# Order of the first loads, scans and casts at the head of an eight-core audio tower

## The edit

SyncE no longer asks for the token bias; ScalarE asks for it in its own queue, ahead of its fill of kp. VectorE scans backward first, then forward over the first 250 tokens and over the remaining 500 as two scans. TensorE takes the backward scan's product first, and waits for the last piece of the forward scan ahead of part 1. The earliest time of "prepare" in the scheduler goes from 10.0 to 13.0, so that GpSimd's list has the first root ahead of the cast of the causal tile.

```diff
-FROM = {"scan": 4.7, "prepare": 10.0, "picks": 110.0, "b2": 90.0, "bias1": 60.0, "rhs": 170.0, "w2": 30.0}
+FROM = {"scan": 4.7, "prepare": 13.0, "picks": 110.0, "b2": 90.0, "bias1": 60.0, "rhs": 170.0, "w2": 30.0}
@@ SyncE
                 for name, dst, src in (("x", xin, x), ("first", w_first[:], first),
-                                       ("b_tok", b_tok[:], b_tok_in.partition_broadcast(128)),
                                        ("wqvk", w_qvk[:].rearrange("p c n -> p (c n)"), wqvk_in),
@@ TensorE, tok
                 if p == 0:
                     pe.wait_ge(s_load["first"], 16)
-                for n, way in enumerate((fwd, bwd)):
+                if p == 1:
+                    pe.wait_ge(s_scan, 3)
+                for n, way in enumerate((bwd, fwd)):
                     if p == 0:
                         pe.wait_ge(s_scan, n + 1)
@@ ScalarE, load
+                act.dma_start(b_tok[:], b_tok_in.partition_broadcast(128)).then_inc(s_load["b_tok"], 16)
 
                 act.wait_ge(s_const, 1)
@@ VectorE, scan
-                v.tensor_scalar(fwd[:, 0:1], xin[:, 0:1], 1.0 / ALPHA, None, ALU.mult)
                 v.tensor_scalar(bwd[:, T - 1:T], xin[:, T - 1:T], 1.0 / ALPHA, None, ALU.mult).then_inc(s_ends, 1)
+                v.tensor_scalar(fwd[:, 0:1], xin[:, 0:1], 1.0 / ALPHA, None, ALU.mult).then_inc(s_ends, 1)
                 dve.wait_ge(s_ends, 1)
-                factor = decay[:].broadcast_to([128, T - 1])
-                v.tensor_tensor_scan(fwd[:, 1:T], factor, xin[:, 1:T], fwd[:, 0:1], ALU.mult, ALU.add).then_inc(s_scan, 1)
-                v.tensor_tensor_scan(bwd[:, 0:T - 1][:, ::-1], factor, xin[:, 0:T - 1][:, ::-1],
+                v.tensor_tensor_scan(bwd[:, 0:T - 1][:, ::-1], decay[:].broadcast_to([128, T - 1]), xin[:, 0:T - 1][:, ::-1],
                                      bwd[:, T - 1:T], ALU.mult, ALU.add).then_inc(s_scan, 1)
+                dve.wait_ge(s_ends, 2)
+                v.tensor_tensor_scan(fwd[:, 1:TP], decay[:].broadcast_to([128, TP - 1]), xin[:, 1:TP],
+                                     fwd[:, 0:1], ALU.mult, ALU.add).then_inc(s_scan, 1)
+                dve.wait_ge(s_scan, 2)
+                v.tensor_tensor_scan(fwd[:, TP:T], decay[:].broadcast_to([128, T - TP]), xin[:, TP:T],
+                                     fwd[:, TP - 1:TP], ALU.mult, ALU.add).then_inc(s_scan, 1)
```

## The computation

```python
def _ewma_scan(xt):                       # along the 750 tokens
    def step(carry, xi):
        carry = ALPHA * xi + (1.0 - ALPHA) * carry
        return (carry, carry)
...
fwd = _ewma_scan(xt)
bwd = _ewma_scan(xt[::-1])[::-1]
ewma = jnp.moveaxis((fwd + bwd) * 0.5, 0, 1)
h = jnp.einsum('btc,dc->btd', ewma, W) + b        # b: the token bias
h = h + _L0_attn_ref(_layernorm(h), Wqvk, Wo)     # causal, 16 heads
h = h + _L0_ffn_ref(_layernorm(h), ...)           # top-1 of 8 experts
h = h + _L1_attn_ref(_layernorm(h), Wqkv, Wo)     # rotary, causal
h = h + _L1_ffn_ref(_layernorm(h), rhs)           # int8 product
```

## Where the time went without the edit

| | |
|---|---|
| median of 3 timed runs | 302.24 us (302.09 to 304.01) |
| profiled execution, slowest core (core 2) | span 301.2 us |
| spans of the 8 cores | 295.6 to 301.2 us (core 7: 299.7, core 4: 296.2) |
| TensorE busy, share of the span | 270.8 us, 90% |
| VectorE | 226.9 us, 75% |
| ScalarE | 191.0 us, 63% |
| GpSimd | 68.3 us, 23% |

### One profiled run, no edit

The page is one execution under the profiler, slowest core; times in us unless marked ns, Lnnn a source line. Parts: engine busy times, 40 slices in busy tenths (PEclk is TensorE's granted clock), DMA queues, the critical chain, the costliest instruction groups (busy, mean ns, idle before and its releaser), DMA issues. The chain is left out here.

```text
span 301.2 us, 6589 instructions; the slowest of 8 cores (295.6 to 301.2 us)
## 1 busy us (share of the span) xinstructions
PE 270.8 (90%) x2434; PEld 186.1 (62%) x2434; DVE 226.9 (75%) x686; ACT 191.0 (63%) x329; POOL 68.3 (23%) x127
## 2 busy tenths in 40 slices
PE   8777999989999999998979799799997999999942
PEld 4536986667655576566846598665765766666421
DVE  5637768988879999800589699698982998895685
ACT  8657576677756736769056664691874778875711
POOL 9441003313211112500146100340020111220220
PEclk9979999999999999999997999999998999999985
DMA  7300494891000000000000005600353000000011
GB/s 100 107 0 2 140 226 118 182 332 41 2 3 0 3 4 0 4 0 0 2 1 0 0 2 152 156 2 0 106 131 77 2 0 3 2 8 28 1 32 39
DMA packets 10737, 15.15 MB, mean 50 GB/s; under 512 B 1378, under 2 KB 8528, under 8 KB 10704
## 3 DMA queue, kind: packets, MB, share of 16 engines
q1 hardware_dynamic: 10596, 14.69, 18.7%
q10 hardware_dynamic: 108, 0.02, 0.0%
HBM read 10.84 MB, written 3.84 MB: 49 GB/s over the span
## 5 line engine op out<-in xcount | busy, mean ns | idle before, releaser
L1246 ACT ACTIVATE probs<-st 125x500 f32<-125x500 f32 x168 | 91.2, 586 | 39.0 <-PE st L964 35.9
L1546 DVE CUSTOM_DVE_ANT_0 bank<-bank,causal 125x500 f32<-125x500 f32 (+1 forms) x128 | 76.6, 629 | 8.4 <-PE bank L933 7.8
L933 PE MATMUL bank<-kp,qp 96*125 96x250 bf16 (+1 forms) x384 | 69.1, 270 | 2.8 <-DMA kp<-spread 1.7
L964 PE MATMUL st<-qp,kp 99*125 99x250 bf16 (+1 forms) x384 | 60.0, 264 | 3.0 <-ACT probs L1246 2.3
L1411 POOL TENSOR_SCALAR_AFFINE_SELECT probs<-probs 125x500 f32<-125x500 f32 x48 | 30.8, 645 | 134.2 <-ACT probs L1246 134.1
L933 PEld LDWEIGHTS bank<-kp,qp 96*125 96x125 bf16 x384 | 43.3, 137 | 25.9 <-issue 10.9
L982 PE MATMUL acc<-probs,va 125*17 125x250 f32 (+1 forms) x768 | 52.8, 353 | 0.1
L1549 DVE TENSOR_REDUCE mx<-bank 125x1 f32<-125x250 f32 (+2 forms) x88 | 41.7, 484 | 8.9 <-PE bank L933 5.0
L964 PEld LDWEIGHTS st<-qp,kp 99*125 99x125 bf16 x384 | 39.1, 137 | 14.4 <-ACT probs L1246 11.4
L1193 ACT ACTIVATE qp<-bank 3x1000 bf16<-3x1000 bf16 (+1 forms) x28 | 27.4, 994 | 9.0 <-PE bank L1169 6.8
L1193 ACT ACTIVATE xt<-bank 128x500 f32<-128x500 f32 (+4 forms) x24 | 12.8, 533 | 22.1 <-PE bank L851 12.2
(11 more groups left out here) (187 smaller groups left out, 400.7 us busy)
## 6 DMA issues: line engine op xcount, KB each, us to landing
spread<-parts SPq DMA_DIRECT2D x8, 375.0 KB, 5.4
qp<-spread SPq DMA_DIRECT2D x24, 125.0 KB, 3.1
kp<-spread SPq DMA_DIRECT2D x24, 125.0 KB, 3.4
w<-in_w SPq DMA_DIRECT2D x2, 512.0 KB, 8.3
w_qvk<-in_wqvk SPq DMA_DIRECT2D x1, 768.0 KB, 9.3
w_qkv<-in_wqkv SPq DMA_DIRECT2D x1, 768.0 KB, 9.9
w_o<-in_wo SPq DMA_DIRECT2D x2, 256.0 KB, 8.9
misc<-in_misc SPq DMA_DIRECT2D x1, 506.0 KB, 5.7
```

What stands on the lines that cost most here:

```text
L933: last = mm(o[0:TB, j * n + k:j * n + k + w], qp[0:KROWS, p, h0 + j, i % BP * TB:(i % BP + 1) * TB], kp[layer][0:KROWS, (k0 + k) // TP, h0 ...
L964: last = mm(st[n % SBANKS][0:TB, j * nq:(j + 1) * nq], kp[layer][:, kb // BP, h, kb % BP * TB:(kb % BP + 1) * TB], qp[:, p, h, TP - nq:TP] ...
L1246: nc.scalar.activation(probs[:, chunk % RING, half * 500:(half + 1) * 500], st[n % SBANKS][0:TB, 0:500], ACT.Exp, scale=scale).then_inc(s_ ...
L1546: ins = v.tensor_tensor_reduce(o[0:TB, 0:n], o[0:TB, 0:n], causal[:, SPLIT * TB - n:SPLIT * TB], 1.0, NEG, ALU.add, ALU.max, to)
```

## Measured

Slower: a run takes 1.5% more time than it did.

The changed kernel took 306.05 us, median of 4 runs (304.50 to 308.52), against 302.16 us for the kernel before beside it: a ratio of 1.0148, with the interval 1.0102 to 1.0194. By that interval 3.1 to 5.9 us were lost, where 1.5 us were forecast as won, and the time lies outside the range of 299.0 to 302.2 us.

The account below looks back on a forecast made before the run. The first 16 us were taken as bound by a chain of single steps, not throughput. Core 2 wins 2.2 us less 0.3, net 1.9; others nearer 1; so about 1.5 us gained: 300.8 us, range 299.0 to 302.2.

Parts of the forecast that it names:

- The step that failed: Head of the kernel: the bias now competes with the input that starts the scans, costing an estimated 0.3 us.
- Asked for earlier, the bias comes earlier: Core 2's first add: bias asked for about 1 us earlier in another queue, there by about 8.4; 1.2 us won.
- The shorter forward scan wins 0.6 us: Scans before the first products: 249 of 749 columns take 0.58 us, add at 8.4 instead of 8.99 on core 4.
- The root ahead of the cast wins 1.0 us on core 2: GpSimd after the moments: root no longer waits from 11.39 to 12.36 behind the causal tile's cast; 1.0 us won.
- nearer 1 us on cores like core 4: Net gain at the head on cores where the add waits for the product, against 1.9 us on core 2.
- ScalarE's fill, 0.4 us later, just fits: Fill ends about 0.4 us after 12.29, in time for the transposes' copy, which moves from 14.97 to 12.8.
- No other order moves: Scheduler's lists: the new earliest time moves only the cast in GpSimd's list; no size given.
- Later stages pass the shift on: After the head: stages keeping 90% of TensorE busy pass the gain on, some of it lost in their own waits.
- The rival that was named: Head and later stages: bias delays input by a microsecond, later stages meet transfers worse; about 303.5 us, no separate chance given.

## Looking back

### Why the prediction was wrong

**The main cause.** The forecast was 300.8 us, 1.5 us faster; the kernel took 306.05 against 302.16 us. Moving the token bias from SyncE's queue, where it stood behind the input, to ScalarE's, where it is read beside the input, makes the input land 7.1 us after its issue in place of 3.6, the mean of eight cores. The whole kernel hangs behind that landing. With the bias moved alone the kernel took 304.59 us against 300.67 (ratio 1.0104, interval 1.0050 to 1.0159; the two medians are 1.3% apart, inside it), and the input landed after 6.9 us. With the bias alone put back, and all the rest of the change kept, the input landed after 3.6 us again, and the one execution in which every core kept its usual clock took 299.16 us.

**The step that failed** priced the competition of bias and input at 0.3 us, an estimate without a working. It measured 3.5 us. Bytes alone would have said more: 375 KB landed in 3.0 us, so 128 KB ahead of or among them make about 1.0 us (an estimate). And bytes are not all. The bias is one row of 1 KB read 128 times, and such reads are slow: in one and the same queue it landed 6.2 us after its issue from one row and 4.2 us from 128 copies, and in ScalarE's queue the copies brought the input back from 7.1 to 5.0 us (kernel 301.62 us, ratio 1.0027). The rest, 1.4 us, is the second queue's share beside the input: with 128 copies in SyncE's queue the input landed after 3.5 us, with the same copies in ScalarE's after 5.0. The profile of the kernel before had hinted at the first: on core 4, between 4.25 and 5.75 us, the DMA engines were 0.4 to 0.9 busy and moved 20 to 74 GB/s, and the bias took 5.5 to 7.8 us to land over the eight cores, which I took for time that asking earlier would save. A good part of it was the bias's own slow reading, and asking earlier put it in the input's way.

The Trainium skill says in "DMA: Bandwidth & Descriptors", section "Issuing engines are not separate DMA queues", that transfers started by different engines run on the same 16 DMA engines and interleave, so that a second issuer saves only issue time; and in "Queues, rings and completion order", that each DMA engine takes turns between the queues it has work for. The trace of the changed kernel agrees: the bias was issued 0.9 us earlier (0.81 in place of about 1.7) but, on core 4, input and bias landed 8.0 and 8.2 us after nearly equal issues. In one queue the input, asked for first, was served first (in the kernel before, on the same core, it was there at 3.8 us of the core's time and the bias at 7.3); in two it was not.

**Asked for earlier, the bias comes earlier:** wrong. It was issued 0.9 us earlier and landed 7.4 us after its issue on the mean, at 8.2 us of the core's time, as before (1.7 and 6.5 us). Nothing waited for it only because all else was later.

**The shorter forward scan wins 0.6 us:** right where nothing else holds up the add, and a little small. From the start of the first scan to the first add it is 4.67 us on five cores of the kernel before, and 3.92 or 3.93 on three cores of the kernel with the bias put back and on two of the changed kernel: 0.75 us. On the other five cores with the bias put back the add waits for the bias (three cores, up to 5.30 us) or the first token product for the end of the idle products (two cores, 4.34 and 4.38), so that the mean goes only from 4.84 to 4.45 us. The piece of 249 columns took 0.71 us, not the 0.58 by proportion.

**The root ahead of the cast wins 1.0 us on core 2:** right for that core (2.79 us from the add to the first step of the root before, 1.85 with the order changed alone), but on cores whose causal tile was there in time (3, 4, 7) it was 1.85 before as well, and there is nothing to win. So "nearer 1 us on cores like core 4" does not follow from the forecast's own terms: 0.6 less 0.3 is 0.3 us there. Alone, this order gave 0.9968 of the time (0.9934 to 1.0003), which is not clear of noise.

**ScalarE's fill, 0.4 us later, just fits:** it ended at 12.74 in place of 12.29 us, as forecast. In the changed kernel the fit was not put to the test, as the first transposes begin at 15.46 or later; with the bias from 128 copies in ScalarE's queue they begin at 13.35 or later, and it did fit.

**No other order moves:** right. Apart from the bias's issue, the scans and the exchanged products, the scheduler's lists for all engines are the old ones; on GpSimd only the first root and the cast change places.

**Later stages pass the shift on:** right, with the sign reversed: 3.5 us at the second part's transposes, 2.4 us in the mean span of the profiled executions, 3.1 to 5.9 us in the time.

**Not foreseen: the clock.** The late input leaves TensorE without work for 2.0 to 5.0 us behind the idle products that open the kernel. On six of the eight cores its granted clock was lower afterwards, 0.50 on core 4, whose 24 token products took 7.57 us; on the two cores where it stayed at 1.00, behind 3.2 us without work, they took 5.55. Five cores lost 1.4 to 1.8 us more this way between first scan and first add, and one lost 0.9 (5.36 to 5.71 and 4.84, in place of 3.92). Part of it comes back, since three cores of the kernel before had a drop of their own one stage on (next section but one), and no core of the changed kernel had.

**The rival that was named** (the bias delays the input, 303.5 us) was the right one, with a delay of 1 us where it measured 3.5. Its second half, later stages that meet their transfers worse, was not looked into.

### What to carry to other kernels

Before a small load is moved to a second queue to "start earlier", look at what it will run beside: if the first critical load is in flight then, its landing is what the move changes. A load that reads one short row for every partition can take longer than the same bytes from rows of their own (6.2 against 4.2 us to landing here): look in the transfer rate for slices with busy DMA engines and few GB/s, and keep such a load behind the critical one in the same queue, or lay it out in memory once per partition. Read such a change core by core: the slowest core of eight need not be the same afterwards.

### What the runs showed that was not expected

- 128 reads of one row of 1 KB are slow without a second queue: 6.2 us to landing against 4.2 from 128 rows, in the same queue at the same place.
- TensorE's clock can be lower after a short gap at the head. On cores 0, 2 and 6 of the kernel before, TensorE was idle 1.6 to 1.9 us ahead of the first transposes and the eight query and key products behind them took 5.06 to 5.37 us; on the five cores with 0.75 to 0.87 us idle they took 3.67. The length of the gap does not decide it alone: with only GpSimd's order changed, they took 5.37 us behind 1.01 us idle (core 3) and 3.67 behind 1.35 us (core 6). The rows of core 2 of the kernel before show the clock:

```profile
12.00:16.00 4.00, 1.36 (x7) 0.79 (x6) 3.34 (x11) 1.29 (x3) 2.66 (x8) 0.94 0.00 0
16.00:21.00 5.00, 4.95 (x8) 1.69 (x7) 1.25 (x4) 1.79 (x5) 1.47 (x3) 0.71 0.00 0
```

- Left open: with the bias put back, 8 of 9 executions on two chips had two or more cores at a mean granted clock of 0.87 to 0.89 and spans some 17 us longer, and so had all six with the copied bias in SyncE's queue; of the kernel before it was 3 of 31 (clocks of 0.87 to 0.93), of the changed kernel and of the one with the bias moved alone none in 4 each. Why was not tested. In practice the 299.16 us are seldom to be had as long as it is so.
